# A 20-row distance product in fp32r in place of bf16, with its rows cast by GpSimd and computed three groups ahead

**Profile.** How to read it: one execution, slowest core, us unless ns; L and a number is a source line. 1 busy time by engine, 2 the same in 40 slices (tenths; PEclk the granted TensorE clock), 3 DMA queues, 4 the chain that set the end, 5 groups by cost and what they waited for, 6 DMA issues and landing times.

```text
span 1720.0 us, 41101 instructions
## 1 busy us (share of the span) xinstructions
PE 1618.0 (94%) x9862; PEld 1292.9 (75%) x9862; DVE 1077.3 (63%) x2995; ACT 942.4 (55%) x2928; POOL 721.5 (42%) x1148
## 2 busy tenths in 40 slices
PE   6999999999999999999789999999999997994787
PEld 5977777777777777777578888888888886993454
DVE  6837777777777777777655555555555545898232
ACT  4768888888888888888433333333333332551111
POOL 0056666666666666666211110111111001772575
PEclk9999999999999999999899999999999998996898
DMA  7253333333333333333631222221111240111774
GB/s 186 65 164 94 95 95 94 95 94 95 94 95 94 94 95 95 95 95 94 156 81 71 73 78 80 80 75 70 70 70 77 77 105 7 49 60 42 225 226 118
DMA packets 215819, 164.28 MB, mean 96 GB/s; under 512 B 41023, under 2 KB 207884, under 8 KB 212547
## 3 DMA queue, kind: packets, MB, share of 16 engines
q1 hardware_dynamic: 184826, 96.77, 21.1%
q0 software_dynamic: 16544, 57.40, 9.5%
q10 hardware_dynamic: 14400, 9.55, 2.0%
HBM read 82.33 MB, written 85.50 MB: 98 GB/s over the span
## 4 chain that ended last, share of the span: by engine, by line
PE 87%; DMA 4%; DVE 3%; issue 3%; POOL 2%; ACT 2%; ACTq 0%; POOLq 0%; DVEq 0%
PE bank L1480 31%; PE bank L1513 16%; PE bank L1501 13%; PE bank L1464 9%; PE bank L1520 3%; PE bank L1545 3%; PE bank L1401 3%; PE bank L1553 2%; DMA arena<-rows_dram,arena 2%; POOL out L729 1%; PE bank L1406 1%; PE bank L1408 1%; DMA arena<-adj,gidx 1%; PE bank L1384 1%; ACT arena L846 1%
## 5 line engine op out<-in xcount | busy, mean ns | idle before, releaser
L820 ACT ACTIVATE arena<-bank,tables 128x128 f32<-128x128 f32 x2048 | 583.6, 368 | 125.7 <-PE bank L1464 125.5
L1480 PE MATMUL bank<-arena 128*125 128x128 f32 x4096 | 582.7, 285 | 1.1 <-ACT arena L820 1.1
L1480 PEld LDWEIGHTS bank<-arena 128*125 128x125 f32 x4096 | 485.2, 187 | 117.1 <-issue 115.5
L654 POOL TENSOR_SCALAR arena<-iota_row,held 128x125 f32<-128x125 f32 x768 | 464.1, 616 | 235.0 <-PE bank L1480 212.7
L1143 DVE SCALAR_TENSOR_TENSOR arena<-arena,tables,bank 125x128 f32<-125x128 f32 x1023 | 351.5, 344 | 190.7 <-PE bank L1480 182.0
L1513 PE MATMUL bank<-V,arena 125*125 125x256 f32 x1250 | 297.3, 383 | 5.9 <-ACT arena L846 5.9
L846 ACT COPY arena<-bank 125x500 f32<-125x500 f32 (+1 forms) x175 | 90.6, 533 | 380.3 <-PE bank L1520 380.3
L1117 DVE TENSOR_TENSOR arena<-iota_row,tables 128x250 f32<-128x250 f32 x640 | 266.9, 417 | 6.2 <-ACT tables L802 6.1
L1513 PEld LDWEIGHTS bank<-V,arena 125*125 125x125 f32 x1250 | 224.1, 189 | 38.3 <-ACT arena L846 10.6
L674 POOL COPY gidx<-arow 125x1 uint32 (+1 forms) x25 | 37.4, 1498 | 459.9 <-DVE wk_sb L1184 459.9
L1184 DVE CUSTOM_DVE_ANT_0 arena<-arena 125x3200 f32<-125x3200 f32 x25 | 87.4, 3494 | 222.6 <-ACT arena L829 222.6
(11 more groups left out here) (239 smaller groups left out, 1589.8 us busy)
## 6 DMA issues: line engine op xcount, KB each, us to landing
adj<-arena SPq DMA_DIRECT2D x512, 125.0 KB
q_dram<-arena ACTq DMA_DIRECT2D x25, 125.0 KB, 2.4
wq_sb<-q_dram SPq DMA_DIRECT2D x25, 125.0 KB, 7.8
rows_dram<-tables SPq DMA_DIRECT2D x25, 125.0 KB
rows_dram<-x SPq DMA_DIRECT2D x25, 125.0 KB
arena<-term_rows SPq DMA_DIRECT2D x192, 8.0 KB
V<-in_x SPq DMA_DIRECT2D x5, 560.0 KB
tables<-in_x SPq DMA_DIRECT2D x5, 560.0 KB
```

The lines of the kernel that those rows point to most:

```text
L654: ins = nc.gpsimd.tensor_scalar(Xs[:, j % STAGES, k, :], iota_row[:, 0:TILE], held[:, h, c:c + 1], None, ALU.is_equal)
L820: ins = nc.scalar.activation(Ys[:, q, k, :], bank[2 + s][:, k * LO:(k + 1) * LO], ACT.Relu, scale=nval_tab[:, bass.ds(i, 1)])
L1480: ins = mm(o, Xs[:, j % STAGES, k, :], Ys[:, j % STAGES, k, :], start=(k % SUB == 0), stop=(k % SUB == SUB - 1))
```

**Old kernel.**

- time, median of 3 runs: 1726.22 us (1724.36 to 1737.94)
- the profiled execution's own time: 1721.78 us
- its span in the profile: 1720.0 us
- TensorE matmuls busy: 1618.0 us, 94% of the span
- VectorE busy: 1077.3 us, 63%
- ScalarE busy: 942.4 us, 55%
- GpSimd busy: 721.5 us, 42%
- share of the chain that ended last, the products' line / the distance line: 31% / 9%
- distance products, first and last start: 122.7 us, 830.2 us
- one weight load: distance (20x128 bf16) / product (128x125 fp32): 91 ns / 187 ns
- one one-hot on GpSimd (128x125): 616 ns, 768 of them

**Task.**

```python
q, k, v = linear(x, wq, bq), linear(x, wk, bk), linear(x, wv, bv)
src, dst = edge_index[0], edge_index[1]
scores = jnp.sum(q[dst] * k[src], axis=-1) * scale
scores = scores + (edge_weight[:, None] @ we + be)[:, 0]
seg_max = jax.ops.segment_max(scores, dst, num_segments=n)
exp_s = jnp.exp(scores - seg_max[dst])
denom = jax.ops.segment_sum(exp_s, dst, num_segments=n)
attn = exp_s / jnp.maximum(denom[dst], 1e-12)
out = jax.ops.segment_sum(v[src] * attn[:, None], dst, num_segments=n)
```

**Modification.** The distance product now reads fp32r operands. Two new regions in the arena hold them: `dist_r`, the rows (two slots of 1024 columns on 20 partitions), and `rhs_r`, the right side. GpSimd copies the right side once ahead of the loop, and each load of rows, 1024 columns for eight groups, from the bf16 slot into the fp32r slot. In the loop that copy stands in GpSimd's order ahead of the one-hots of the fifth group of each eight, for the eight groups that come next. SyncE reloads a bf16 slot once it has been cast, TensorE waits for the cast in place of the load. Distances are made three groups ahead in place of two, in four banks (2, 3, 6, 7) in place of two (2, 3); the products stay in banks 0, 1, 4 and 5.

```diff
+        ROWS_AT_COL = SBLK * SUB * TABW + LOADG * CHUNK
+        ROWS_COLS = 2 * LOADG * CHUNK
+        with nc.sbuf_tensor("rows_r", [P, ROWS_AT_COL + ROWS_COLS + GC * LO], F32R) as rows_r:
+            pass
+        dist_r = rows_r[0:GC * DIST, ROWS_AT_COL:ROWS_AT_COL + ROWS_COLS].rearrange("p (s c) -> p s c", s=2)
+        rhs_r = rows_r[0:GC * DIST, ROWS_AT_COL + ROWS_COLS:ROWS_AT_COL + ROWS_COLS + GC * LO]
...
+        DIST_AHEAD = 3
+
+        def dist_bank(j):
+
+            return bank[(2, 3, 6, 7)[j % STAGES]]
...
             def put(g, j, i):
                 if j % LOADG == LOADG - 2 and not (isinstance(i, int) and i == TURNS - 1):
-                    sp.wait_ge(dist_done, g + 2)
+                    sp.wait_ge(rows_cast, 2 * i + j // LOADG + 2)
                     load_rows(2 * i + j // LOADG + 2, j // LOADG)
...
+            def cast_rows(n, s, loads):
+                pool.wait_ge(rows_in[s], 16 * 3 * loads)
+                wait_from(pool, dist_done, LOADG * (n - 1))
+                pool.sem_inc(pool_mark, 1)
+                nc.gpsimd.tensor_copy(dist_r[:, s, :], dist_rows[:, s, :]).then_inc(rows_cast, 1)
+
+            pool.wait_ge(dist_in, 16 * (1 + GC))
+            nc.gpsimd.tensor_copy(rhs_r, dist_rhs[:, :]).then_inc(rows_cast, 1)
+            pool.wait_ge(ones_set, 1)
+            cast_rows(0, 0, 1)
+
             def pool_one_hots(g, j, i):
...
+                if j % LOADG == 4 and not (isinstance(i, int) and i == TURNS - 1 and h):
+                    cast_rows(2 * i + h + 1, 1 - h, i + 1 + h)
                 if j % LOADG in OWN:
                     return
...
             def columns(g, j, i):
-                s, q = j % 2, j % STAGES
+                q = j % STAGES
                 act.wait_ge(dist_done, g + 1)
                 wait_from(act, prod_done, g - STAGES + 1)
                 for k in range(GC):
                     i = g * GC + k
-                    ins = nc.scalar.activation(Ys[:, q, k, :], bank[2 + s][:, k * LO:(k + 1) * LO], ACT.Relu,
+                    ins = nc.scalar.activation(Ys[:, q, k, :], dist_bank(j)[:, k * LO:(k + 1) * LO], ACT.Relu,
                                                scale=nval_tab[:, bass.ds(i, 1)])
...
-            def distances(g, s, j, loads):
+            def distances(j, loads):
                 if j % LOADG == 0:
-                    pe.wait_ge(rows_in[j // LOADG], 16 * 3 * loads)
+                    pe.wait_ge(rows_cast, 2 * loads + j // LOADG)
                 c = j % LOADG * CHUNK
-                mm(bank[2 + s][:, 0:GC * LO], dist_rows[:, j // LOADG, c:c + CHUNK], dist_rhs[:, :], start=True,
+                mm(dist_bank(j)[:, 0:GC * LO], dist_r[:, j // LOADG, c:c + CHUNK], rhs_r, start=True,
                    stop=True).then_inc(dist_done, 1)
 
-            distances(0, 0, 0, 1)
-            distances(1, 1, 1, 1)
+            for j in range(DIST_AHEAD):
+                distances(j, 1)
...
-                    if k == SUB and not (isinstance(i, int) and i == TURNS - 1 and j >= BODY - 2):
-                        distances(g + 2, s, (j + 2) % BODY, i + 1 + (j + 2) // BODY)
+                    if k == SUB and not (isinstance(i, int) and i == TURNS - 1 and j >= BODY - DIST_AHEAD):
+                        distances((j + DIST_AHEAD) % BODY, i + 1 + (j + DIST_AHEAD) // BODY)
```

More of the change, by code:

```diff
@@ L206, in gnn_moe @@
         dist_rows = view(LOADG * CHUNK)[0:GC * DIST, :].bitcast(BF16).rearrange("p (s c) -> p s c", s=2)
+        assert at[0] == ROWS_AT_COL
+        at[0] += ROWS_COLS + GC * LO
         assert at[0] <= edges_end
@@ L304, in gnn_moe @@
         terms_stored = sem("terms_stored")
-        codes_held, pool_x_ready = sem("codes_held"), sem("pool_x_ready")
+        codes_held, pool_x_ready, rows_cast = sem("codes_held"), sem("pool_x_ready"), sem("rows_cast")
         code_set, idx_set, rel_set, tabT_done, tab_set, keep_set = (sem(n) for n in (
@@ L1452, in _ @@
             pe.wait_ge(vs_ready, NT)
-            pe.wait_ge(dist_in, 16 * (1 + GC))
-            pe.wait_ge(ones_set, 1)
             pe.wait_ge(keep_set, 1)
             pe.wait_ge(tab_set, SBLK)
-            def distances(g, s, j, loads):
+            def distances(j, loads):
                 if j % LOADG == 0:
-                    pe.wait_ge(rows_in[j // LOADG], 16 * 3 * loads)
+                    pe.wait_ge(rows_cast, 2 * loads + j // LOADG)
                 c = j % LOADG * CHUNK
-                mm(bank[2 + s][:, 0:GC * LO], dist_rows[:, j // LOADG, c:c + CHUNK], dist_rhs[:, :], start=True,
+                mm(dist_bank(j)[:, 0:GC * LO], dist_r[:, j // LOADG, c:c + CHUNK], rhs_r, start=True,
                    stop=True).then_inc(dist_done, 1)
-            distances(0, 0, 0, 1)
-            distances(1, 1, 1, 1)
+            for j in range(DIST_AHEAD):
+                distances(j, 1)
             def product(g, j, i):
```

**Outcome.** Change in run time: +2.9%.

| | before | after |
|---|---|---|
| time | 1727.79 us (median of 10) | 1775.29, 1775.68, 1779.21 and 1782.14 us |
| ratio, 95% interval | 1 | 1.0288 (1.0238 to 1.0338) |
| span of the profiled execution | 1720.0 us | 1779.2 us |
| the edge loop, first to last distance product | 707.5 us | 762.1 us |
| distance product, median record | 385 ns | 497 ns |

Six of the ten timed executions of the changed kernel, and none of the ten of the kernel before, ran at a mean granted clock of 0.69 and took 2404 to 2413 us; every comparison leaves them out, and why they occur is not known.

The account below looks back on a forecast made before the run. TensorE was taken to bound the edge loop at 1.38 us a group; without drains, 1.17 us with waits, saving 108 us over 512 groups, less some 4 us for the first cast: 1623 us, range 1597 to 1682.

Parts of the forecast that it names:

- drained on both sides of the distance product: Edge loop, TensorE: the array drains before and after the bf16 distance product, weight loader idle 0.23 us; the change removes this.
- if fp32r lets loads run ahead: Edge loop, TensorE: condition that fp32r hides weight loads, as in the score stage, bringing a group to 1.09 us.
- The sum's 1.09 us: Edge loop, TensorE's time a group without drains: 8 x 0.107 + 0.23 us, in place of 1.38 us.
- The terms behind it: Edge loop, engines binding after TensorE: ScalarE 1.14 us a group, GpSimd with the cast 1.11 us a group.
- The cast was put at 1.5 us: Edge loop, GpSimd: casting 1024 columns takes 1.5 us, making 8.9 us per eight groups.
- The strongest danger named: Edge loop, GpSimd: a slow cast of 4.5 us, 1.50 us a group, kernel 1790 us; any slower result had chance 0.06.
- The 1.17 us a group: Edge loop: expected period with waits between engines included, saving 0.21 us in each of 512 groups, 108 us.
- The third group ahead and the four banks: Edge loop, distances made earlier into more banks: claimed only to keep ScalarE fed, with no saving of their own.

**Why the prediction was wrong.**

The prediction was 1623 us (1597 to 1682), faster; the kernel took 1775 to 1782 us against 1728 us, a ratio of 1.029.

**Main cause.** The fp32r distance product costs TensorE, which bounds the loop, 0.11 us more in each of the 512 groups: the period went from 1.38 to 1.49 us, and the loop from 707.5 to 762.1 us, 54.6 of the 59.2 us between the two profiles. With the product alone put back to bf16, and the casts, banks and order kept, the kernel took 1731.9 us, 0.4% above the kernel before, and most groups 1.38 us again.

**Where TensorE loses time was read rightly.** The prediction took the array to be drained on both sides of the distance product, as the weight loader idles for 0.23 us there. It put a group without drains at 1.09 us. With the operands widened by zeros from 20 to 128 rows undisturbed groups took 1.09 us in bf16 and 1.10 to 1.12 us in fp32r.

**The step that failed: "if fp32r lets loads run ahead".** The sum's 1.09 us stood on this condition: that with fp32r operands weights are loaded while the product ahead of them still streams. The evidence was the score stage, where fp32r products of 512 columns follow each other every 0.23 us with their loads hidden. Those products differ from the distance product in their type, and also in that they and their neighbours contract 128 rows. The prediction took the type for the cause; it was the rows. In fp32r with 20 rows the loader still idled for 0.24 us. In bf16 with 128 rows the idle time went and the kernel took 1668.6 us, 3.1% less than before, with no cast. The 20 rows among neighbours of 128 cost 0.29 us a group in bf16 (1.38 less 1.09) and 0.38 us in fp32r (1.49 less 1.11).

The Trainium skill, page "TensorEngine Tiling (Array Packing)", section "Key Properties", says that changing the tiling mode of the array, and not only the tile, drains TensorE; its section "Available Configurations" lists a mode with row tiles of 32 rows each. The runs agree with that as far as they go: the drain came and went with the row count and under both types. They do not show the mode itself.

**Why fp32r made it worse.** While the array is drained, the distance product's weight load lies bare, and it went from 91 to 181 ns. That is 90 of the 110 ns. The other 20 ns fit slower streaming: with 128 rows, where loads are hidden, fp32r took 1.11 us a group and bf16 1.09 us. With half of the columns left out the fp32r period fell by 0.11 us, so 512 columns stream in about 0.22 us, and slower streaming can't be the main part. That the load is bare is inferred from these three numbers; no record shows it by itself.

The Trainium skill, page "TensorE: Matmul & The Clock Gate", section "Weight-path perf modes", says that weights are loaded faster when there are 128 of them and the type isn't FP32, and gives about a factor of two as measured. The records, 91 ns in bf16 and 181 ns in fp32r for the same 20 x 128, differ by that factor, and agree if fp32r is counted with FP32.

**The terms behind it.** The cast was put at 1.5 us and measured 1.1 us. The strongest danger named was a cast of 4.5 us and a kernel at 1790 us; the measured time lies near that figure by chance, since no such cast occurred. What the sum left out was the wait before the cast, on average 2.0 us, until its rows land. It cost nothing here, as TensorE was slower still. With the drains gone it bound: the widened fp32r kernel took 1700.6 us, and with the cast two groups later 1682.7 us.

**The 1.17 us a group was too low even without drains.** The prediction compared busy times of TensorE, ScalarE and GpSimd. In both kernels without drain and without the cast's wait the loop took 1.28 to 1.29 us a group, with TensorE waiting for VectorE's one-hots and VectorE for the stores of its four stages (50.3 us from 250 to 650 us in bf16, 43.9 us in fp32r). In the kernel before VectorE waited 4.7 us for them in the same 400 us. That slower groups gave the stores their time is argued; no run changed the stores or the stages.

**The third group ahead and the four banks** were said only to keep ScalarE fed. With the casts they cost 0.4% together when the product was put back to bf16; apart from the casts they were not tried.

**What to carry to other kernels.**

When two neighbours on TensorE do not overlap, list everything in which they differ (type, rows contracted, columns) before one of these is blamed; a stage that overlaps well may differ in two of them. A product that contracts few rows among products that contract 128 is worth trying with zeros as padding: here it gave 3.1% with one memset more, where the change of type lost 2.9%. And when a bound of 1.38 us a group is to fall to 1.1, the waits that the old bound hid (here, stores that free a stage and loads that a new step waits for) belong in the sum, not the busy times alone.

**What the runs showed of the hardware that was not expected.**

- The 20-row product costs 0.29 us (bf16) or 0.38 us (fp32r) a group more than the same product with 128 rows, of which 108 hold zeros.
- Zeros are nearly free in the weight load: its record is 98 ns with 128 rows and 91 ns with 20 in bf16, 190 and 181 ns in fp32r.
- fp32r streams 512 columns about as fast as bf16 (1.11 against 1.09 us for a whole group), but loads its weights in twice the time.
- GpSimd's cast of 20 x 1024 from bf16 to fp32r took 1.03 us (median) to 1.10 us (mean) in the changed kernel, 1.0 to 1.1 ns a column, where its copy of 32 columns takes 209 ns, 6.5 ns a column.
